# Cross attention: scores as products of 64 rows, in alternating halves of TensorE's rows

### Which function is being tuned?

```python
# x 8x64x512, ctx 8x1601x512, 16 heads of 32; one transformer block
x = x + xattn(layernorm(x), ctx, ctx, mask)      # cross attention
x = x + attn(layernorm(x))                       # self attention with distance embeddings
x = x + ffn(x)                                   # causal low-rank attention, 8 experts, top 2

def xattn(Q, K, V, mask):
    q, k, v = heads(Q @ WQ.T + bq), heads(K @ WK.T + bk), heads(V @ WV.T + bv)
    scores = einsum('bhqd,bhkd->bhqk', q, k) / sqrt(32)
    attn = softmax(where(mask == 0, 1e-9, scores))
    return einsum('bhqk,bhkd->bhqd', attn, v) @ WO.T + bo
```

### Which lines change?

The scores of a pair become products of 64 rows instead of 128: two heads fill 64 rows, and the zeros for the other two heads go. Successive products take pieces whose keys lie in opposite halves of the partitions, and write to different PSUM banks. For that, the early pieces (j = 0, 1) of the keys are made with the heads moved by two: chunk c begins at feature 128c + 64, and the last chunk wraps round, so `wk` gets 64 more columns and `bias_k` a second set of four. The early pieces lie in `kT_early`, which reuses the space of `qT`, and `kT_wrap`; the late pieces in `kT_late`. Queries are loaded in both halves of the partitions, with four transfers in place of one. The order of the key and value jobs changes; their number doesn't. The part left out of the diff sets the constants, the wider buffers, and the wider inputs on the host.

```diff
@@ -75,6 +76,7 @@
     c[:, C_LIST:C_LIST + 8] = P * (1 + np.arange(8))
     c[:, C_TOKEN:C_TOKEN + NT] = 1 + P * np.arange(NT) + p[:, None]
     c[:, C_PAD] = 1 + T + p
+    c[:, C_HALF32:C_HALF32 + 2] = p[:, None] % 64 // 32 == np.arange(2)
     return c
 
 
...
@@ -269,24 +271,23 @@
 
 
     if first:
-        out = (keys_of(0, 0) + [("C0", NC - 1)] + keys_of(0, 1) + [("Q0",), ("A0",)] + keys_of(0, 2, 3)
-               + iteration(0, keys_of(1, 0) + values_of(0) + keys_of(1, 1) + values_of(1) + keys_of(1, 2, 3) + values_of(2, 3), start=True)
-               + iteration(1, values_of(4, 5, 6, 7, 8, 9, 10, 11, 12), start=True))
+        out = (keys_of(3, 0) + [("C0", NC - 1)] + keys_of(3, 1) + [("Q0",), ("A0",)] + keys_of(0, 2, 3)
+               + iteration(0, keys_of(0, 0, 1) + keys_of(1, 2) + values_of(0) + keys_of(1, 3) + values_of(1, 2, 3, 4), start=True)
+               + iteration(1, values_of(5, 6, 7, 8, 9, 10, 11, 12), start=True))
     else:
-        out = (iteration(0, keys_of(1, 1) + values_of(9) + keys_of(1, 2) + values_of(10))
-               + iteration(1, values_of(11, 12) + keys_of(1, 3)))
+        out = (iteration(0, keys_of(1, 2) + values_of(8) + keys_of(1, 3) + values_of(9))
+               + iteration(1, values_of(10, 11, 12)))
     if not more:
-        for p, (c, j) in enumerate(((2, 0), (2, 2), (3, 0), (3, 2)), 2):
+        for p, (c, j) in enumerate(((1, 0), (2, 2), (2, 0), (3, 2)), 2):
             out += iteration(p, keys_of(c, j, j + 1))
         return out + iteration(6, []) + iteration(7, []) + [("O", NP - 2), ("L", NP - 1), ("PV", NP - 1), ("O", NP - 1)]
-    out += iteration(2, keys_of(2, 0, 1, 2, 3))
-    out += iteration(3, keys_of(3, 0, 1, 2, 3), middle=[("C", 0)])
+    out += iteration(2, keys_of(1, 0, 1) + keys_of(2, 0, 1))
+    out += iteration(3, keys_of(2, 2, 3) + keys_of(3, 2, 3), middle=[("C", 0)])
     out += iteration(4, values_of(0, 1, 2, mark="'"), middle=[("C", 1)])
-    out += iteration(5, keys_of(0, 0, mark="'") + values_of(3, mark="'") + keys_of(0, 1, mark="'") + values_of(4, mark="'"),
-                     middle=[("C", 2)])
-    out += iteration(6, values_of(5, mark="'") + keys_of(0, 2, mark="'") + values_of(6, mark="'") + keys_of(0, 3, mark="'"),
-                     early=[("C", 3)])
-    out += iteration(7, values_of(7, 8, mark="'") + keys_of(1, 0, mark="'"), early=[("Q",)], middle=[("A",)])
+    out += iteration(5, values_of(3, 4, 5, mark="'"), middle=[("C", 2)])
+    out += iteration(6, keys_of(0, 0, 1, 2, mark="'") + values_of(6, mark="'"), early=[("C", 3)])
+    out += iteration(7, keys_of(3, 0, mark="'") + keys_of(0, 3, mark="'") + keys_of(3, 1, mark="'") + values_of(7, mark="'"),
+                     early=[("Q",)], middle=[("A",)])
     return out
 
 
...
@@ -335,12 +336,29 @@
             return keep["spent"][-1]
 
         SLOTS, ctx_s, ctx_ready = CTX_SLOTS, keep["ctx_s"], keep["ctx_ready"]
-        kT = sb("kT", [P, 2, 2, KPAD], F16)
+
+
+        kT_late = sb("kT_late", [P, 2, 2, 2 * KC], F16)
+        kT_wrap = sb("kT_wrap", [P, 2, 2 * KC], F16)
+        kT_early = keep["qT"][:].bitcast(F16).rearrange("p k t -> p (k t)")[:, 0:8 * KC].rearrange(
+            "p (c i n) -> p c i n", c=2, i=2)
+
+        def keys_at(c, i, j):
+
+            cols = slice(j % 2 * KC, (j % 2 + 1) * KC)
+            if j >= 2:
+                return kT_late[:, c % 2, i, cols]
+            return kT_wrap[:, i, cols] if c == NK - 1 else kT_early[:, c % 2, i, cols]
+
+        def pair_chunk(p, j):
+
+            return (p // 2, p % 2 * S) if j >= 2 else ((p - 1) // 2 % NK, (p + 1) % 2 * S)
+
         v = sb("v", [P, 2, 2, NKT, D], F16)
         prob = sb("prob", [P, 2, KPAD])
         prob_s = sb("prob_s", [P, 2, 2, NKT * P], F16)
         probT = sb("probT", [P, 2, 2, NKT, P], F16)
-        q_raw = sb("q_raw", [P, NK, S])
+        q_raw = sb("q_raw", [P, 2, NK, S])
         q_s = sb("q_s", [P, 2, H, S], F16)
         mask_raw = sb("mask_raw", [P, KEYS], I32)
         mask01 = sb("mask01", [P, KEYS], BF16)
...
@@ -365,6 +383,10 @@
         const, bias_k = keep["const"], keep["bias_k"]
         wk, wv = keep["wk"], keep["wv"]
 
+        def key_bias(c, j):
+            col = c if j >= 2 else NK + c
+            return bias_k[:, col:col + 1]
+
         def tile_keys(kt):
             return P if kt < NKT - 1 else TAIL
 
...
@@ -405,7 +427,9 @@
             @block.sync
             def _(sp):
                 def small(b):
-                    sp.dma_start(q_raw[:], io["qT"][:, :, bass.ds(b * S, S)]).then_inc(q_in, 16)
+                    for odd in range(2):
+                        for rows in range(2):
+                            sp.dma_start(q_raw[rows * S:(rows + 1) * S, odd], io["qT"][odd * S:(odd + 1) * S, :, bass.ds(b * S, S)]).then_inc(q_in, 16)
 
                 def mask(b):
                     for half in range(2):
...
@@ -468,14 +492,13 @@
             def _(act):
                 def queries(b):
 
-                    act.wait_ge(q_in, 16 * b + 16)
+                    act.wait_ge(q_in, 64 * b + 64)
                     for h in range(4):
-                        nc.scalar.activation(q_s[:, 0, h::4, :], q_raw[:], ACT.Copy,
-                                             scale=const[:, C_HEAD32 + h:C_HEAD32 + h + 1]).then_inc(q_hi, 1)
+                        nc.scalar.activation(q_s[:, 0, h::4, :], q_raw[:, h // 2], ACT.Copy,
+                                             scale=const[:, C_HALF32 + h % 2:C_HALF32 + h % 2 + 1]).then_inc(q_hi, 1)
 
                 def keys(bank, c, j):
-                    nc.scalar.activation(kT[:, c % 2, 0, j * KC:(j + 1) * KC], bank[:, 0:KC], ACT.Identity,
-                                         bias=bias_k[:, c:c + 1]).then_inc(job_hi, 1)
+                    nc.scalar.activation(keys_at(c, 0, j), bank[:, 0:KC], ACT.Identity, bias=key_bias(c, j)).then_inc(job_hi, 1)
 
                 def values(bank, half, kt):
                     n = tile_keys(kt)
...
@@ -535,7 +558,7 @@
                         elif s[0] == "Q0":
                             queries(0)
                         elif s[0] == "C":
-                            act.wait_ge(job_done, a.done(("K", NK - 1, s[1])))
+                            act.wait_ge(job_done, max(a.done(("K", c, s[1])) for c in range(NK)))
                             context_high(nc, act, keep, a.b + 1, s[1])
                         elif s[0] == "Q":
                             act.wait_ge(scores, a.pair(NP))
...
@@ -563,7 +586,7 @@
                     for h in range(4):
                         dve.wait_ge(q_hi, 4 * b + h + 1)
                         last = nc.vector.scalar_tensor_tensor(
-                            out=q_s[:, 1, h::4, :], in0=q_raw[:], scalar=const[:, C_HEAD32 + h:C_HEAD32 + h + 1],
+                            out=q_s[:, 1, h::4, :], in0=q_raw[:, h // 2], scalar=const[:, C_HALF32 + h % 2:C_HALF32 + h % 2 + 1],
                             in1=q_s[:, 0, h::4, :], op0=ALU.mult, op1=ALU.subtract)
                     last.then_inc(q_ready, 1)
 
...
@@ -573,8 +596,7 @@
                     nc.vector.tensor_scalar(mask01[:], mask_raw[:], 0, None, ALU.not_equal).then_inc(mask_ready, 1)
 
                 def keys(bank, c, j):
-                    cols = slice(j * KC, (j + 1) * KC)
-                    low(kT[:, c % 2, 1, cols], bank[:, 0:KC], kT[:, c % 2, 0, cols], bias_k[:, c:c + 1]).then_inc(job_lo, 1)
+                    low(keys_at(c, 1, j), bank[:, 0:KC], keys_at(c, 0, j), key_bias(c, j)).then_inc(job_lo, 1)
 
                 def values(bank, half, kt):
                     n = tile_keys(kt)
...
@@ -654,8 +676,9 @@
                     return last
 
                 def keys(bank, c, j):
+                    first = c * P if j >= 2 else c * P + S
                     for k in range(NK):
-                        last = three(bank[:, 0:KC], lambda i: wk[:, i, k, c * P:(c + 1) * P],
+                        last = three(bank[:, 0:KC], lambda i: wk[:, i, k, first:first + P],
                                      lambda i: ctx_s[:, i, k, j * KC:(j + 1) * KC], k == 0, k == NK - 1)
                     last.then_inc(job_done, 1)
 
...
@@ -669,13 +692,16 @@
                 def pair_scores(a, p):
                     if p == 0:
                         pe.wait_ge(q_ready, a.b + 1)
-                    if p % 2 == 0:
-                        pe.wait_ge(job_lo, a.done(("K", p // 2, NC - 1)))
+                    pe.wait_ge(job_lo, max(a.done(("K", pair_chunk(p, j)[0], j)) for j in range(NC)))
                     if not (a.first and p == 0):
                         pe.wait_ge(scores_read, a.pair(p))
-                    for j in range(NC):
-                        last = three(ps_s[:, j, 0:KC], lambda i: q_s[:, i, 2 * p:2 * p + 2, :].rearrange("p h s -> p (h s)"),
-                                     lambda i: kT[:, p // 2 % 2, i, j * KC:(j + 1) * KC], True, True)
+                    for early in range(2):
```

(32 more changed lines are left out.)

### Where does the old version spend its time?

The page is one execution under the profiler, slowest core; times in us unless marked ns, Lnnn a source line. Parts: engine busy times, 40 slices in busy tenths (PEclk is TensorE's granted clock), DMA queues, the critical chain, the costliest instruction groups (busy, mean ns, idle before and its releaser), DMA issues. The chain is left out here.

```text
span 1409.3 us, 26553 instructions
## 1 busy us (share of the span) xinstructions
PE 1241.9 (88%) x11338; PEld 797.7 (57%) x11338; DVE 902.3 (64%) x1365; ACT 833.6 (59%) x994; POOL 74.0 (5%) x41
## 2 busy tenths in 40 slices
PE   5899999999999999999999738987377689999995
PEld 2445555555555555545555424765245678888883
DVE  5345756656666566566575615446758899999982
ACT  3446766766667677666676722502034478888872
POOL 0000000000000000000000000003002101111110
PEclk9999999999999999999999958978788699999998
DMA  6327466566575764665754562430105499999981
GB/s 222 92 60 137 74 136 134 82 140 116 99 150 93 133 139 76 144 125 97 151 97 77 101 199 88 120 67 24 37 23 228 159 304 372 365 359 367 368 299 45
DMA packets 301365, 214.93 MB, mean 153 GB/s; under 512 B 233520, under 2 KB 259760, under 8 KB 301104
## 3 DMA queue, kind: packets, MB, share of 16 engines
q1 hardware_dynamic: 298944, 207.74, 56.2%
q0 software_dynamic: 2304, 5.51, 2.0%
HBM read 147.15 MB, written 12.58 MB: 113 GB/s over the span
## 5 line engine op out<-in xcount | busy, mean ns | idle before, releaser
L653 PE MATMUL x_ring<-ctx_s,wk_s 128*128 128x402 f16 x1536 | 275.6, 333 | 6.2 <-DVE ctx_s L122 2.5
L653 PE MATMUL x_ring<-wv_s,ctx_s 128*128 128x512 f16 (+1 forms) x1248 | 280.3, 379 | 0.0
L1597 DVE SCALAR_TENSOR_TENSOR e_w<-e_raw,e_w 128x2048 f16<-128x2048 f32 x90 | 204.1, 2285 | 27.9 <-ACT e_w L1593 27.9
L653 PEld LDWEIGHTS x_ring<-ctx_s,wk_s 128*128 128x128 f16 x1536 | 149.7, 98 | 124.2 <-DVE x_kT L559 4.5
L653 PEld LDWEIGHTS x_ring<-wv_s,ctx_s 128*128 128x128 f16 (+1 forms) x1248 | 123.4, 99 | 139.9
L1593 ACT ACTIVATE e_w<-e_raw 128x2048 f16<-128x2048 f32 x90 | 169.5, 1902 | 0.0
L1805 PE MATMUL e_ps<-e_outT,e_w 128*128 128x128 f16 x2880 | 165.4, 220 | 2.6 <-DVE e_w L1597 1.4
L1805 PEld LDWEIGHTS e_ps<-e_outT,e_w 128*128 128x128 f16 x2880 | 163.3, 98 | 3.3 <-DVE e_w L1597 1.6
L492 ACT ACTIVATE x_prob<-x_ps_s,x_shift 128x1608 f32<-128x1608 f32 x64 | 102.5, 1601 | 79.5 <-PE x_ps_s L653 79.5
L653 PE MATMUL x_ps_s<-x_kT,x_q_s 128*128 128x402 f16 x768 | 144.8, 338 | 3.9 <-DVE x_kT L559 3.9
L559 DVE SCALAR_TENSOR_TENSOR x_prob_s<-x_prob,x_prob_s 128x1601 f16<-128x1601 f32 x64 | 116.7, 1824 | 28.0 <-ACT x_prob_s L508 28.0
(11 more groups left out here) (249 smaller groups left out, 1188.8 us busy)
## 6 DMA issues: line engine op xcount, KB each, us to landing
e_raw<-in_w SPq DMA_DIRECT2D x90, 1024.0 KB, 7.2
ctx_raw<-in_ctxT SPq DMA_DIRECT2D x32, 804.0 KB, 5.7
x_mask_raw<-in_mask SPq DMA_DIRECT2D x16, 400.2 KB, 6.2
x_probT<-x_prob_s SPq DMA_TRANSPOSE x128, 4.5
scratch_q_rel<-p_x SPq DMA_DIRECT2D x8, 256.0 KB, 3.7
scratch_q_rel<-p_attnT SPq DMA_DIRECT2D x8, 256.0 KB, 3.8
q_rel<-scratch_q_rel SPq DMA_DIRECT2D x4, 512.0 KB, 7.3
rows<-in_bias_row POOLq DMA_DIRECT2D x1, 1536.0 KB, 11.0
```

Source lines behind the costliest of these rows:

```text
L653: last = nc.tensor.matmul(out, a(i), b(j), start=(start and n == 0), stop=(stop and n == 2))
L1597: self.nc.vector.scalar_tensor_tensor(out=self.part(n, 1), in0=self.raw[:, n % RAW], scalar=W_SCALE, in1=self.part(n, 0), op0=ALU.mult, op ...
```

### How long did it take before?

| what | value |
|---|---|
| time, median of 3 runs | 1410.77 us (1410.41 to 1411.01) |
| the profiled execution's own time | 1411.22 us |
| its span in the profile | 1409.3 us |
| TensorE matmul (PE) | 1241.9 us busy, 88% |
| TensorE weight load (PEld, overlaps PE) | 797.7 us, 57% |
| VectorE (DVE) | 902.3 us, 64% |
| ScalarE (ACT) | 833.6 us, 59% |
| mean granted TensorE clock | 0.939 of full speed |

### What did the forecast say?

TensorE's own work was taken to bound cross attention. About 5 us in each of seven batches, 35 us, plus 3 in the last gave 38 to 40; 1410.8 - 40 = 1371 us, range 1350 to 1395.

### What happened to the run time?

Faster: a run takes 1.4% less time than it did.

| what | before | after |
|---|---|---|
| time, median | 1410.59 us (1408.17 to 1411.01, 4 runs) | 1389.9 us (1388.2 to 1393.07, 4 runs) |
| ratio, 95% interval | | 0.986 [0.9837, 0.9882] |
| the profiled execution's own time | 1411.22 us | 1388.2 us |
| its span | 1409.3 us | 1386.0 us |
| mean granted TensorE clock | 0.939 | 0.928 |

The change gains 20.7 us, about half of the 40 that were forecast. Lines of the page of the kernel after that answer to the earlier trace rows: busy time and mean length, then the idle time ahead.

A forecast was written before the change was run, and what follows sets the result against it.

The forecast's parts named there:

- What bounds the kernel: Cross attention, 120 to 720 us: TensorE's own work sets the pace, busy 581.7 of 600 us; ScalarE and VectorE have room.
- Two products side by side: Scores: products in different row halves run together, so a pair's twelve take about 1.0 us, not 2.04; 64 us at most.
- Pair 3's wait: Pair 3's output products, already waiting 1.47 us: shorter scores add about 1 us a batch, longer query issue about 1 more.
- The step that failed: Longer wait ahead of pair 3's output products: about 1 us from shorter scores, 1 from query issues; no clock loss counted.
- The new order of the jobs: Iteration after pair 3's wait: three value jobs in place of two key and two value jobs, 1 us given back.
- The balance: Each of seven batches keeps about 5 of 8 us after the wait and job order costs, 35 us together.
- the 3 forecast: Last batch: output products wait 1.43 us in an iteration, a loop through softmax engines and turn; 3 of 8 us counted.

### Why the prediction had the direction right and the size twice too large

**What bounds the kernel: right.** The prediction held that TensorE's own work sets the pace in cross attention, with 581.7 of 600 us busy. Shorter score products did shorten the kernel, from 1410.6 to 1389.9 us.

**Two products side by side: right, slightly too large.** The prediction took a pair's twelve score products from 2.04 to about 1.0 us, on the assumption that products in opposite row halves run together. They take 1.13 us, so a pair gains 0.91 us, 7.3 a batch and not 8. With all twelve in the same half (so that the late pieces' scores belong to the wrong keys), they took 2.14 us and the kernel 1459.6 us, 3.4% above the kernel before. The Trainium skill, "TensorE: Matmul & The Clock Gate", section "The mechanism", says that tiles in different row groups overlap and start about 4 ns apart; the trace agrees, with both starts at 303.53 us.

**Pair 3's wait: right in size, partly by luck.** Once a batch the output products of pair 3 wait for their turned probabilities. The prediction let that wait grow by 2 us a batch: 1 for the shorter score block, 1 for four query loads in place of one ahead of the turn. It grew from 14.2 to 28.3 us over seven batches (from the second pair's scores of the first batch to the same point of the last), 2.0 a batch. As means of the seven, TensorE began to wait 5.75 us after the low half of the probabilities was ready in place of 6.56, 0.8 earlier, and the turn was issued 3.35 us after that moment in place of 1.25, 2.1 later and not 1. What brought the sum back to 2.0 is a term that the prediction did not have: from issue to landing the turn took 6.35 us in place of 7.25. Why it was shorter isn't shown.

**The step that failed: a longer wait was priced at its own length.** While TensorE stands idle for about 4 us there, its granted clock drops from 1.00 to 0.50, and the output products behind it take up to 2.24 us in place of 1.30, the next scores and value products being slower too. At full speed each of the two iterations around the wait would take 10.14 us (1.13 for the scores, 7.78 for three value tiles, 1.23 for the output products). In seven batches the two took 105.5 + 78.5 = 184.0 us. Less 14 x 10.14 = 142.0 and the waits of 28.3, that leaves 13.7 us to the clock, 2.0 a batch; before, one batch alone showed such a loss, of 1.6 us. The sum had no such term. With sixteen useless products put into the idle time, the clock stayed at 1.00, the output products took 1.30 us, and the second of the two iterations took its 10.14 us in each of the seven batches. But seven batches took only 7.0 us less, by one execution of each kernel: the other 6.7 us came back as waiting, since the stall ahead of pair 3's output products, filler included, summed to 31.6 us in place of 28.3, and that ahead of pair 1's to 3.8 in place of 0.8. The Trainium skill, same page, section "The HAM clock gate (the "warmup" mystery)", says that an idle TensorE drops to half its clock; the rows of this kernel show that, 1.00 to 0.50.

**The new order of the jobs: near in size by luck, wrong in place.** The prediction gave back 1 us a batch in the iteration behind pair 3's wait, which holds three value jobs in place of two key and two value jobs. There TensorE did not wait in any of the seven batches. The cost came in iteration 1, where pair 0's output products now stand directly behind the last value tile and wait 1.41 us for VectorE's half of it. Over seven batches these waits are 9.8 us in place of 1.4, pair 1's 0.8 in place of 0.4, and 3.7 us of small waits for keys went: 5.1 us net, 0.7 a batch. Taking it out gains nothing by itself: with a key job put back behind the value tiles, the wait vanished, another of about 1 us came for pair 1's turn, and seven batches took 665.0 us against 664.4.

**The balance.** A batch was to gain 8 - 2 - 1 = 5 us. By the parts above it gains 7.3 - 2.0 - 1.7 (clock, less what it cost before) - 0.7 (order) = 2.9; the trace has (683.7 - 664.4) / 7 = 2.8. So the clock is the largest part of what the forecast missed, and the score block the next. In the last batch, from the second pair's scores to the last pair's, the gain was 54.8 - 53.3 = 1.5 us, half of the 3 forecast.

**The main cause of the measured outcome** is the queue. The four query loads stand ahead of pair 3's turn, TensorE waits about 4 us for it, and the clock falls. With the loads moved two iterations later and nothing else touched, the turn of one batch was issued 0.35 us after its data, the wait fell to 1.32 us, the output products were back at 1.30 us, and the kernel took 1374.2 us, 2.55% below the kernel before; seven batches took 18.7 us less than after the change. In two of the seven batches waits of 2.77 and 2.59 us remained and the clock still fell. The other way round, the kernel before with four query loads in place of one, and nothing else, went from 1408.9 to 1428.6 us, and its seven batches took 18.9 us more. So three further loads in that place cost about 19 us there, where the prediction had counted 7: that is 12 of the 19 us by which the change fell short. That 1374.2 us is near the 1371 forecast doesn't bear the forecast out, as the loads were in their old place in its sum.

### What carries over to other kernels?

When a change takes 1 us from the engine that bounds a kernel, look at the waits that engine already has: the freed time ahead of them can come back as waiting. Ask also what small transfers the change adds ahead of an urgent one in the same queue. And where a wait of TensorE grows to several microseconds, add the slower work behind it to the sum; even useless products in the gap can be cheaper than the gap, though here half of what they saved came back as other waits.

### What did the runs show of the hardware that was not expected?

TensorE did not keep to the program's order between its row halves. With six products for one half followed by six for the other, the seventh started 0.36 us after the first and ahead of the fourth, and the block took 1.48 us, where twelve in a single half took 2.14. The Trainium skill, "TensorE: Matmul & The Clock Gate", section "The mechanism", says that products start in the program's order; these records differ, and here the measurement decides. The profile models the ends of such records, so the reading rests on their starts and on the length of the block.

A transfer of half the size isn't half as long to issue: in one batch, the four query loads of 64 KB hold the queue for 3.08 us, 0.77 each, and one of 128 KB holds it for 0.98 to 1.21 in the kernel before.

And idle time of similar length isn't always punished. In the kernel before with four loads, the iteration behind waits of 3.09 and 3.48 us ran at full speed (12.45 us), while behind one of 3.32 us it took 13.18. In the kernel before as it was, a wait of 2.65 us cost nothing more, and one of 2.37 us was followed by an iteration of 13.87 us. So the length of the wait alone does not tell whether the clock falls.
